# Graph attention on one core: the last batch's score row spread by matmuls, and its feed-forward part in quarters

**Profiler page.** One profiled execution on the slowest core, in us unless ns is written; L12 is line 12 of the kernel. 1 busy time (PEld: TensorE's weight loads), 2 busy tenths in 40 slices (PEclk: granted clock), 3 DMA queues, 4 the chain that ended last, 5 costly groups with the idle time before them and its releaser, 6 DMA issues.

```text
span 1722.6 us, 36184 instructions
## 1 busy us (share of the span) xinstructions
PE 1584.4 (92%) x13119; PEld 1319.3 (77%) x13120; DVE 1452.3 (84%) x2520; ACT 1382.1 (80%) x1858; POOL 1004.7 (58%) x1425
## 2 busy tenths in 40 slices
PE   5548999999999999999999999999999999999965
PEld 3336878788787887788887887888777888888854
DVE  5877699879998899979999799988999798898583
ACT  4177499879988799878997799878997799999660
POOL 4064367447575566656575566656666475675271
PEclk9769999999999999999999999999999999999988
DMA  8266499749986698678977699868976698798572
GB/s 262 57 147 115 94 190 162 120 95 189 174 151 117 123 187 164 118 122 160 189 141 117 113 184 178 137 98 152 190 156 112 104 172 172 129 133 147 101 118 36
DMA packets 780882, 242.45 MB, mean 141 GB/s; under 512 B 746368, under 2 KB 774016, under 8 KB 780576
## 3 DMA queue, kind: packets, MB, share of 16 engines
q1 hardware_dynamic: 771744, 231.70, 72.1%
q0 software_dynamic: 8960, 8.42, 4.3%
HBM read 38.54 MB, written 16.94 MB: 32 GB/s over the span
## 4 chain that ended last, share of the span: by engine, by line
PE 49%; DVE 18%; ACT 13%; issue 10%; DMA 5%; POOL 3%; SPq 1%; DVEq 0%; ACTq 0%; POOLq 0%
PE ps L129 11%; PE ps L1260 7%; PE ps L1261 7%; PE ps L1266 7%; DVE p_lo L1041 5%; PE ps L138 5%; PE ps L1280 4%; PE ps L1293 3%; ACT p_hi L925 3%; ACT xr L912 3%; DVE xr L1034 3%; PE ps L1341 2%; DMA cat<-f_rows 2%; ACT xr L918 2%; DVE ht_lo L1066 2%
## 5 line engine op out<-in xcount | busy, mean ns | idle before, releaser
L1260 PE MATMUL ps<-pt_hi,hv_hi 128*128 128x256 f16 x2048 | 463.8, 274 | 26.4 <-DMA pt_hi<-p_hi 26.4
L1261 PE MATMUL ps<-pt_hi,hv_lo 128*128 128x256 f16 x2048 | 463.7, 274 | 0.0
L1041 DVE SCALAR_TENSOR_TENSOR p_lo<-xr,rden,p_hi 128x1024 f16<-128x1024 f32 x320 | 409.6, 1280 | 30.4 <-ACT p_hi L925 30.4
L925 ACT ACTIVATE p_hi<-xr,rden 128x1024 f16<-128x1024 f32 x320 | 365.4, 1142 | 32.8 <-POOL rden L849 32.8
L847 POOL TENSOR_SCALAR den<-sums 128x1 f32<-128x1 f32 x320 | 156.4, 489 | 363.2 <-ACT xr L918 361.2
L918 ACT ACTIVATE xr<-xr,shift 128x1024 f32<-128x1024 f32 x320 | 365.5, 1142 | 2.4 <-POOL shift L862 2.4
L1034 DVE CUSTOM_DVE_ANT_0 xr<-cat,mask_add 128x1024 f32<-128x1024 f32 x256 | 311.2, 1217 | 7.5 <-DMA cat<-f_rows 7.5
L912 ACT ACTIVATE xr<-xr,f1h 128x1024 f32<-128x1024 f32 x256 | 292.6, 1143 | 5.5 <-DVE mx L1034 5.5
L849 POOL TENSOR_TENSOR rden<-den,minus_one 128x1 f32<-128x1 f32 x320 | 268.3, 838 | 26.7
L860 POOL TENSOR_SCALAR zt<-mx,f1h 128x1 f32<-128x1 f32 x256 | 197.6, 772 | 120.0 <-DVE mx L1034 117.1
L1266 PE MATMUL ps<-pt_lo,hv_hi 128*128 128x256 f16 x2048 | 266.3, 273 | 0.9 <-DMA pt_lo<-p_lo 0.9
(11 more groups left out here) (192 smaller groups left out, 3193.3 us busy)
## 6 DMA issues: line engine op xcount, KB each, us to landing
cat<-f_rows SPq DMA_DIRECT2D x32, 512.0 KB, 4.6
out<-xx SPq DMA_DIRECT2D x32, 256.0 KB, 2.4
xx<-in_x SPq DMA_DIRECT2D x28, 256.0 KB, 3.3
out<-fin POOLq DMA_DIRECT2D x28, 256.0 KB, 5.3
pt_hi<-p_hi SPq DMA_TRANSPOSE x320, 3.3
pt_lo<-p_lo SPq DMA_TRANSPOSE x320, 3.3
adj_i<-in_adj SPq DMA_DIRECT2D x4, 1024.0 KB, 11.7
f2o<-f2o_rows SPq DMA_DIRECT2D x8, 512.0 KB, 4.4
```

Of the source, the lines that this page charges most:

```text
L925: nc.scalar.activation(p_hi[:, k % P_SLOTS, :], xr[:, k % X_SLOTS, :], ACT.Copy, scale=rden[:, k % 8:k % 8 + 1]).then_inc(hi_done, 1)
L1041: nc.vector.scalar_tensor_tensor(p_lo[:, k % P_SLOTS, :], xr[:, k % X_SLOTS, :], rden[:, k % 8:k % 8 + 1], p_hi[:, k % P_SLOTS, :], ALU.mu ...
L1260: nc.tensor.matmul(to, vh, hi, start=t == 0, stop=False)
L1261: nc.tensor.matmul(to, vl, hi, start=False, stop=False)
```

**Timings so far.**

| what | value |
| --- | --- |
| measured time, median of 3 | 1722.63 us (1721.34 to 1722.68) |
| profiled execution, span | 1722.6 us |
| TensorE (PE) busy | 1584.4 us, 92% |
| VectorE (DVE) busy | 1452.3 us, 84% |
| ScalarE (ACT) busy | 1382.1 us, 80% |
| GpSimd (POOL) busy | 1004.7 us, 58% |
| PE busy from 1560 to 1600 us | 40.0 of 40 us |
| PE busy from 1630 to 1650 us | 10.9 of 20 us |
| PE busy from 1700 to 1723 us | 6.1 of 23 us |

**Reference program.**

```python
h = jnp.maximum(_layernorm(x), 0.0)
x = x + _L0_gnn_ref(h, adj, W, b)                  # deg*(mi + b) + adj @ mj; this x is "x1" in the kernel
h = jnp.maximum(_layernorm(x), 0.0)
# one graph attention layer, per head:
#   Wh = x @ W;  f1 = Wh @ a[:O];  f2 = Wh @ a[O:]
#   e = leaky(f1[:, None] + f2[None, :]), masked by adj;  softmax(e) @ Wh
h = elu(_gat_heads(h, adj, W_heads, a_heads))      # 4 heads, joined to 1024 features
out = elu(_gat_heads(h, adj, W_out[None], a_out[None])[:, 0])
ffn = jnp.maximum(out @ w1 + b1, 0.0) @ w2 + b2
y = ffn + out
x = x + (y - mean(y)) / sqrt(var(y) + eps) * ln_gamma + ln_beta
```

**Patch.** Only the last batch is treated in another way. Its f2 column is spread into a PSUM tile (`psC`) by 8 matmuls of a broadcast column against the identity, and the masked rows of its layer 2 read that tile; for this, `f12o` is written ahead of `valo_lo`. Its feed-forward part runs in four quarters of 256 tokens, in transposed layout, with the bias b2 per partition, and is turned back by TensorE transposes before the norm. Its x1 stays on chip, GpSimd adds beta to it, and the last step adds it to the normed rows, which are then stored plainly; the store of x1 and the accumulating DMA of this batch are gone. The feed-forward offsets of batch 6 change too. The diff, cut to its core (declarations and the calls that follow the offsets are left out):

```diff
-        CLOSING = dict(ff1_0=-1, ff2_0=2, ff1_1=4, ff2_1=6, hidden_0=1, hidden_1=5, y_0=4, y_1=9, save_f2o=-22, load_f2o=-16)
-        LAST = dict(ff1_0=3, ff2_0=3, ff1_1=5, ff2_1=7, hidden_0=2, hidden_1=5, y_0=4, y_1=8, save_f2o=-13, load_f2o=-12)
+        CLOSING = dict(ff1_0=-1, hidden_0=1, ff2_0=2, y_0=4, rstd_0=5, gain_0=6, rescale_0=7, add_0=8,
+                       ff1_1=4, hidden_1=5, ff2_1=6, y_1=9, rstd_1=10, gain_1=11, rescale_1=12, add_1=13, save_f2o=-22, load_f2o=-16)
+        BESIDE_LAST = dict(ff1_0=-1, hidden_0=1, ff2_0=1, y_0=5, gain_0=7, rstd_0=12, rescale_0=13, add_0=14,
+                           ff1_1=7, hidden_1=8, ff2_1=10, y_1=13, rstd_1=14, gain_1=14, rescale_1=15, add_1=16, save_f2o=-22, load_f2o=-16)
+
+        QUARTERS = dict(ff1=(-3, -1, 1, 3), hidden=(-2, 0, 2, 4), ff2=(-1, 1, 3, 4), y=(0, 2, 4, 5), turn=(1, 3, 5, 6),
+                        norm=(2, 4, 5, 6), rstd=(2, 4, 5, 6), rescale=(3, 5, 6, 7))
+        SPREAD_F2 = first2[B - 1] + GAP - 7
+        ADD_BETA = first1[B - 1] + 5
...
+        def o2T_quarter(q):
+            return cat[:, q, 0:2 * F].rearrange("p (k n) -> p k n", k=KF)
+        def y_quarter(q):
+            return cat[:, q, 2 * F:4 * F].rearrange("p (t f) -> p t f", f=F)
+        def hidden_quarter(q):
+            return ff_half[:, q % 2 * 512:(q % 2 + 1) * 512].rearrange("p (k n) -> p k n", k=KF)
+        def quarter_bank(ps, q):
+            return ps[:, q % 2 * 512:(q % 2 + 1) * 512]
...
+            def save_quarter(q):
+                sp.wait_ge(q_done, q + 1)
+                tok = slice(2 * q * P, 2 * (q + 1) * P)
+                sp.dma_start(out[B - 1:B, tok, :].rearrange("b (t p) f -> p (b t) f", p=P), y_quarter(q)).then_inc(q_saved, DMA)
...
+                        if s < B - 1 and due(n - u, s, "save_x1"):
...
+            def add_beta(u):
+
+                pool.wait_ge(ln1_yn, 2 * (B - 1))
+                part = xx[:, 2 * u:2 * u + 2, :]
+                nc.gpsimd.tensor_tensor(part, part, beta_bc[:, :].unsqueeze(1).to_broadcast([P, 2, F]), ALU.add).then_inc(beta_added, 1)
...
+            def rstd_quarter(q):
+                pool.wait_ge(q_mv, q + 1)
+                rsqrt(rstd_q[:, 2 * q:2 * q + 2], mv_q[:, 2 * q:2 * q + 2, 1], q_eps, q_pow, None, q + 1, 2)
...
+            def hidden_of_quarter(q):
+                act.wait_ge(q_ff1, q + 1)
+                from_bank = quarter_bank(psD, q).rearrange("p (k n) -> p k n", k=KF)
+                for m in range(KF):
+                    last = nc.scalar.activation(hidden_quarter(q)[:, m, :], from_bank[:, m, :], ACT.Relu, bias=b1_col[:, m:m + 1])
+                last.then_inc(q_hidden, 1)
...
-                    hold(dve, "dve", f2o_in, (b + 1) * DMA)
+                    hold(dve, "dve", *((f2o_in, (b + 1) * DMA) if b < B - 1 else (f2_spread, 1)))
...
-                nc.vector.tensor_tensor_reduce(out=xr[:, k % X_SLOTS, :], in0=cat[:, m, :] if layer == 1 else f2o[:, :], in1=mask_row[:, tile, :], scale=1.0,
+                nc.vector.tensor_tensor_reduce(out=xr[:, k % X_SLOTS, :], in0=cat[:, m, :] if layer == 1 else (f2o if b < B - 1 else psC)[:, :], in1=mask_row[:, tile, :], scale=1.0,
...
-                to = e if layer == 1 else o2T_of(b, i // 4)[:, :, i % 4 * P:(i % 4 + 2) * P]
+                if layer == 1:
+                    to = e
+                elif b < B - 1:
+                    to = o2T_of(b, i // 4)[:, :, i % 4 * P:(i % 4 + 2) * P]
+                else:
+                    to = o2T_quarter(i // 2)
...
                 both = psD[:, :].rearrange("p (t c) -> p t c", t=2)
+                nc.vector.tensor_scalar(f12o[b % 2][:, 2 * q:2 * q + 2, :], both[:, :, F:V], scale(S_FO), None, ALU.mult).then_inc(f12o_done, 1)
                 nc.vector.scalar_tensor_tensor(valo_lo[b % 2][:, 2 * q:2 * q + 2, :], both[:, :, 0:F], VALO_SCALE, valo_hi[b % 2][:, 2 * q:2 * q + 2, :],
-                                               ALU.mult, ALU.subtract)
-                nc.vector.tensor_scalar(f12o[b % 2][:, 2 * q:2 * q + 2, :], both[:, :, F:V], scale(S_FO), None, ALU.mult).then_inc(valo_done, 1)
...
+            def y_of_quarter(q):
+
+                dve.wait_ge(q_ff2, q + 1)
+                from_bank = quarter_bank(psC, q).rearrange("p (k n) -> p k n", k=KF)
+                for m in range(KF):
+                    part = o2T_quarter(q)[:, m, :]
+                    last = nc.vector.scalar_tensor_tensor(part, from_bank[:, m, :], b2_col[:, m:m + 1], part, ALU.add, ALU.add)
+                last.then_inc(q_y, 1)
+
+            def norm_quarter(q):
+
+                dve.wait_ge(q_turned, q + 1)
+                turned = quarter_bank(psB, q).rearrange("p (t f) -> p t f", f=F)
+                for t in range(2):
+                    last = nc.vector.bn_stats(stats_q[:, 2 * q + t, :], turned[:, t, :])
+                last.then_inc(q_stats, 1)
+                hold(dve, "dve", q_stats, q + 1)
+                for t in range(2):
+                    last = nc.vector.bn_aggr(mv_q[:, 2 * q + t, :], stats_q[:, 2 * q + t, :])
+                last.then_inc(q_mv, 1)
+                dve.wait_ge(q_mv, q + 1)
+                for t in range(2):
+                    last = nc.vector.scalar_tensor_tensor(y_quarter(q)[:, t, :], turned[:, t, :], mv_q[:, 2 * q + t, 0:1], gamma_bc[:, :], ALU.subtract, ALU.mult)
+                last.then_inc(q_gain, 1)
+
+            def rescale_quarter(q):
+
+                dve.wait_ge(q_gain, q + 1)
+                dve.wait_ge(q_pow, q + 1)
+                dve.wait_ge(beta_added, q + 1)
+                for t in range(2):
+                    part = y_quarter(q)[:, t, :]
+                    last = nc.vector.scalar_tensor_tensor(part, part, rstd_q[:, 2 * q + t:2 * q + t + 1], xx[:, 2 * q + t, :], ALU.mult, ALU.add)
+                last.then_inc(q_done, 1)
...
+            def spread_f2():
+
+                pe.wait_ge(f12o_done, 4 * B)
+                for t in range(T):
+                    last = nc.tensor.matmul(psC[:, t * P:(t + 1) * P], f12o[(B - 1) % 2][:, t, 1:2].to_broadcast([P, P]), ident[:, :], start=True, stop=True)
+                last.then_inc(f2_spread, 1)
+
+            def ff1_quarter(q):
+
+                pe.wait_ge(elu_done, first2[B - 1] // 2 + q + 1)
+                if q >= 2:
+                    pe.wait_ge(q_hidden, q - 1)
+                to = quarter_bank(psD, q).rearrange("p (k n) -> p k n", k=KF)
+                for m in range(KF):
+                    last = product(to[:, m, :], [(w1_sb[:, k, m * P:(m + 1) * P], o2T_quarter(q)[:, k, :]) for k in range(KF)])
+                last.then_inc(q_ff1, 1)
+
+            def ff2_quarter(q):
+
+                pe.wait_ge(q_hidden, q + 1)
+                if q >= 2:
+                    pe.wait_ge(q_y, q - 1)
+                else:
+                    pe.wait_ge(x_done, K)
+                to = quarter_bank(psC, q).rearrange("p (k n) -> p k n", k=KF)
+                for m in range(KF):
+                    last = product(to[:, m, :], [(w2_sb[:, k, m * P:(m + 1) * P], hidden_quarter(q)[:, k, :]) for k in range(KF)])
+                last.then_inc(q_ff2, 1)
+
+            def turn_quarter(q):
+
+                pe.wait_ge(q_y, q + 1)
+                if q >= 2:
+                    pe.wait_ge(q_gain, q - 1)
+                else:
+                    pe.wait_ge(y_done, 2 * (B - 1))
+                to = quarter_bank(psB, q)
+                for t in range(2):
+                    for k in range(KF):
+                        last = nc.tensor.transpose(to[:, t * F + k * P:t * F + (k + 1) * P], o2T_quarter(q)[:, k, t * P:(t + 1) * P], ident[:, :])
+                last.then_inc(q_turned, 1)
...
+                if n == SPREAD_F2:
+                    spread_f2()
```

More of the change, by code:

```diff
@@ L71, in build @@
         b2_bc = sb("b2_bc", [P, F], F32)
+        b2_col = sb("b2_col", [P, KF], F32)
         gamma_bc = sb("gamma_bc", [P, F], F32)
@@ L255, in _ @@
                     sp.dma_start(b1_col[:, :], b1.rearrange("(k p) -> p k", p=P), allow_slow_non_contiguous=True).then_inc(c_in, DMA)
+                    sp.dma_start(b2_col[:, :], b2.rearrange("(k p) -> p k", p=P), allow_slow_non_contiguous=True).then_inc(c_in, DMA)
                     sp.dma_start(w1_sb[:, :, :], w1.rearrange("(k p) n -> p k n", p=P)).then_inc(c_in, DMA)
@@ L268, in _ @@
                         load_row(sp, 0, m)
-                    sp.wait_ge(c_in, 6 * DMA)
+                    sp.wait_ge(c_in, 7 * DMA)
                 @block.gpsimd
@@ L622, in build @@
         rstd_y = sb("rstd_y", [P, T // 2], F32)
+        stats_q = sb("stats_q", [P, T, 6], F32)
+        mv_q = sb("mv_q", [P, T, 2], F32)
+        rstd_q = sb("rstd_q", [P, T], F32)
         f2o_rows = nc.dram_tensor("f2o_rows", [B, N], F32).ap()
@@ L641, in build @@
         mjhi_done, m_done, x1_half = sem("mjhi_done"), sem("m_done"), sem("x1_half")
-        o2T_done, ff_done, y_done = sem("o2T_done"), sem("ff_done"), sem("y_done")
+        ff_done, y_done = sem("ff_done"), sem("y_done")
```

(65 more changed lines are left out.)

**Estimate beforehand.** The prediction took serial waits at the end of the program as the bound, with no engine at its limit. 1722.6 - 14 (score row) - 18 (tail), with nothing for the beta additions, gave about 1690 us, range 1681 to 1701.

**Outcome.** The edit hardly moved the run time (-0.48%).

The changed kernel takes 1714.49 us, median of 4 runs (1713.67 to 1715.91), against 1722.66 us before: ratio 0.9952, 95% interval 0.9938 to 0.9966. It is faster by 8.2 us, where 32 us were forecast.

The account below looks back on a forecast made before the run.

Parts of the forecast that it names:

- the first masked row of the last batch starts 13 to 14 us earlier: Last batch's score row: spread by matmuls instead of memory, start near 1626 us; all 14 us kept at last attention's end.
- 18 us for the tail: From last attention's end to program end: quarters instead of halves take 18 us instead of 37.4, saving about 18 us.
- The prices of the products: Tail, last quarter: 1.7 us for the first product, 1.8 us for the second without its identity part.
- the beta additions lie in the dense part: GpSimd's beta additions, where TensorE sets the pace: counted as nothing, 2 us at most.
- The strongest way to the other side: Matmuls ahead of older work and beta additions delay last attention, handovers use up tail's saving: 1730 us; slower 0.02.

**Why the prediction was wrong: an early row that was taken up late.**

The direction was right: the change made the kernel faster, 1714.5 us against 1722.7 us. The size was not: 1690 us was forecast. The main cause is order: work that was ready earlier did not stand at the head of the next engine's program. Two changes of order alone (ahead of the last attention, the ELU of batch 6's last pair two steps back; behind it, the last pair's ELU ahead of quarter 1's bias step and quarter 0's norm) took the kernel from 0.9952 to 0.9889 of the time before, with intervals that do not overlap: 10.9 us of the 24 us that were missing. The rest lies in room on TensorE that the forecast did not count and in additions on GpSimd that it counted as free. Counted in the traces, 24 to 25 us of the forecast gain are missing, in three places.

- *Forecast: the first masked row of the last batch starts 13 to 14 us earlier, and all 14 us are kept when the last attention ends.* The first half was nearly right: the row started 12 us earlier when counted from the last scores (2.7 us behind them instead of 14.8), 10.3 us by the clock of the span. (The forecast counted from 1639.66 us, where the second masked row starts; the first one started at 1638.42 us.) The second half failed: the last attention's ELU comes only 1.7 us earlier from the scores, 59.9 against 61.6 us.

  One reason is order. ScalarE, which takes the masked row next, works through its program in order, and there the hidden layer and the last ELU of batch 6 (the batch before the last) stand ahead. That ELU waits for the attention pair that TensorE does behind the spread matmuls and a 3.4 us product. The Trainium skill says in PSUM — Partial Sum Buffer, Engine vs sequencer instructions, that the queues of ScalarE, VectorE and GpSimd are strict FIFO; the trace agrees, with the masked row ready from 1629.3 us and ScalarE idle for 4.0 us ahead of 1636.39. So the first rectified row came 4.5 us earlier, not 12. With the row alone put back to memory the kernel took 0.9982 of the time before instead of 0.9952: the early row is worth 5.2 us. With that ELU of batch 6 moved back two steps, the rectified row came another 4.6 us earlier, but the last ELU only 2.8 us earlier in the trace.

  The other reason is room on TensorE, which the forecast took as given. The spread and three of the quarters' products of 1.7 us each now stand ahead of the last attention. With both orders changed TensorE was busy for 51.6 of the 57.0 us up to there, at a granted clock of 1.00; in the kernel before for 47.0 of 61.6 us, at 0.89 on average. From these figures I estimate that with this work in this place the last attention could come at most 10 us earlier than before (61.6 - 51.6), even without a gap, and not 14. It fits that with the row by memory, but the quarters and batch 6's moved feed-forward part in place, the last ELU came 66.3 us from the scores, 4.7 us later than before. No run separates the two reasons fully.

- *Forecast: 18 us for the tail, 1 to 3 more where quarter two still stands in the way.* It takes 27.5 us, against 37.4 before. The prices of the products were about right (1.7 to 1.9 us each at full clock); the order was left out. VectorE has the bias step of quarter 1 and the norm of quarter 0 ahead of the last pair's ELU, so that ELU, whose exponential ended at 1685.95 us, was done at 1692.7. TensorE stood still meanwhile and did the next product at a granted clock of 0.50, in 3.78 us instead of 1.89. With these two steps of VectorE put behind the ELU, and nothing else changed, the tail took 21.1 us and the kernel 0.9919 of the time before. The 21.1 us are the forecast's upper end: on the chain that is left, VectorE's bias steps and norms of the four quarters follow one another, with GpSimd's inverse roots between them.

- *Forecast: the beta additions lie in the dense part, where TensorE sets the pace, and cost nothing, 2 us at most.* They cost 3.6 us. The distance of two fixed points on either side of them is 136.8 us before, 140.4 us after, and 136.9 us with the additions moved away. GpSimd does the sums' inverses that ScalarE waits for, and four additions of 1.4 to 1.9 us hold these up: ScalarE's wait for them rises from 3.4 to 7.1 us, and falls to 3.9 us with the additions moved. GpSimd's 58% is an average over the span; from 1480 to 1520 us it was busy for 32.4 of 40 us before and 37.9 with the additions. TensorE was busy for 34.6 of 40 us from 1520 to 1560 us, against 38.0 before. A further 0.6 us between this stretch and the scores stays unexplained.

The forecast sum was -14 - 18 + 0 = -32 us. The measured terms are -1.7 - 9.9 + 4.2 = -7.4 us, counted from ScalarE's last `valo_hi` step of batch 6, near 1458 us. The other 2.4 us between the two profiled spans (1722.6 and 1712.8 us) lay ahead of it. No cause is shown for them: that step lies between 1456.6 and 1464.8 us in kernels whose programs are the same up to there.

The strongest way to the other side had been named as TensorE's order and the beta additions together, so that the last attention ends later than before, with 1730 us. Both acted as losses: counted from that `valo_hi` step, the last ELU did come 2.5 us later. But the tail's gain outweighed them.

What stays open: how far the last attention could be brought forward. With both orders changed it ends 56.9 us behind the scores, with TensorE busy for most of the time between; whether batch 6's feed-forward part could be put elsewhere wasn't tried. The two-step order alone does not show in the time (0.9954). On top of the tail's order the ratio falls from 0.9919 to 0.9889, with intervals that overlap; in the traces the last ELU comes 3.4 us earlier by it (56.9 instead of 60.3 us). The tail's order on top of the two-step order takes the ratio from 0.9954 to 0.9889, without overlap.

**What to carry to other kernels.**

When an operand is made available earlier, follow it to the engine that takes it next, and read in that engine's program what stands ahead of the taker and what that waits for; the gain is the advance of the taker's start, not of the operand. Then add up what the engine behind it must still do in that stretch: the gain can't exceed the room that this leaves (here 61.6 - 51.6 = 10 us on TensorE, where 14 were forecast). In a tail cut into smaller parts, put the last part's first step ahead of the earlier parts' last steps on the engine that does both, here VectorE (6.4 us). Work given to an engine with idle time on average is not free when that engine feeds the dense part's chain: look at its busy time in that stretch.

**What the runs showed of the hardware.**

- VectorE's two-input steps took longer beside GpSimd's additions. Beside 7.36 us of additions, two `p_lo` steps took 4.41 us instead of 2.48, and an `ht_lo` 1.75 us instead of 0.75. The Trainium skill states in SBUF — State Buffer, SBUF: two separate sides, that a VectorE step with two SBUF inputs and a GpSimd step that reads SBUF take a shared port in turn, each for the whole instruction; the trace agrees in direction, with these numbers.
- 8 matmuls of a broadcast float32 column against the identity stand in the trace as 16 instructions and took 2.05 us, against 13.8 us in which VectorE waited for the store and the load of the same row in the kernel with the row put back to memory.
- After TensorE had been idle for 3.6 us in the tail, its granted clock was 0.50, the 1.2 GHz level, from 1692.7 to 1696.5 us, and a product took 3.78 us; the same product took 1.89 us at a granted clock of 1.00, where TensorE had not stood still ahead of it.
